# Second attention: value pieces split from the PSUM bank by ScalarE and VectorE, no longer by GpSimd from an fp32 copy

**Profile.** One profiled execution on the slowest core, in us unless ns is written; L12 is line 12 of the kernel. 1 busy time (PEld: TensorE's weight loads), 2 busy tenths in 40 slices (PEclk: granted clock), 3 DMA queues, 4 the chain that ended last, 5 costly groups with the idle time before them and its releaser, 6 DMA issues. The chain is left out here.

```text
span 679.5 us, 13724 instructions; the slowest of 8 cores (674.5 to 679.5 us)
## 1 busy us (share of the span) xinstructions
PE 634.2 (93%) x4706; PEld 341.2 (50%) x4706; DVE 538.0 (79%) x1230; ACT 491.0 (72%) x1363; POOL 276.4 (41%) x397
## 2 busy tenths in 40 slices
PE   5679999999999897999999999999999999999777
PEld 4334322443322354555566655556655556556535
DVE  4379999888888584898889888888788888997556
ACT  2379999899999764786776767776676777766424
POOL 3002224234433002966543255554255555564204
PEclk9799999999999997999999999999999999999879
DMA  5226840000000001000000000010000000010000
GB/s 108 78 63 140 236 98 1 1 3 2 2 1 0 1 2 37 0 1 1 1 1 1 1 2 0 5 29 1 1 2 1 1 1 1 1 36 5 1 1 17
DMA packets 25723, 15.10 MB, mean 22 GB/s; under 512 B 14387, under 2 KB 23477, under 8 KB 25526
## 3 DMA queue, kind: packets, MB, share of 16 engines
q1 hardware_dynamic: 25654, 14.22, 8.8%
HBM read 10.67 MB, written 0.26 MB: 16 GB/s over the span
## 5 line engine op out<-in xcount | busy, mean ns | idle before, releaser
L802 ACT ACTIVATE a_e<-a_score,a_neg_max 128x256 f32<-128x256 f32 (+1 forms) x416 | 189.4, 540 | 20.0 <-DVE a_neg_max L910 19.9
L1558 ACT ACTIVATE a_eT<-a_bank 128x512 f16<-128x512 f32 (+1 forms) x256 | 129.1, 515 | 83.1 <-PE a_bank L1445 83.0
L1681 DVE TENSOR_TENSOR a_eT<-a_bank,a_eT 128x512 f16<-128x512 f32 (+1 forms) x256 | 147.5, 586 | 41.2 <-ACT a_eT L1558 38.2
L1660 POOL TENSOR_SCALAR a_e<-a_e,a_recip 128x1601 f32<-128x1601 f32 x64 | 102.8, 1606 | 158.3 <-DVE a_recip L1713 158.2
L910 DVE TENSOR_REDUCE a_neg_max<-a_score 128x2 f32<-128x512 f32 (+1 forms) x208 | 134.4, 679 | 34.6 <-PE a_score L699 33.7
L1460 PE MATMUL a_score<-ctx,a_qA 128*128 128x512 f16 (+1 forms) x768 | 151.6, 333 | 0.8 <-DVE a_qA L1678 0.8
L1703 DVE TENSOR_SCALAR_CACHE_REDUCE a_e<-a_score,mask_fill 128x1024 f32<-128x1024 f32 (+1 forms) x128 | 134.0, 1047 | 3.0 <-PE a_score L1460 2.5
L1445 PE MATMUL a_bank<-ident,a_e 128*128 128x128 f32 (+1 forms) x832 | 132.7, 278 | 1.2 <-DVE a_eT L1681 1.1
L1445 PEld LDWEIGHTS a_bank<-ident,a_e 128*128 128x128 f32 (+1 forms) x832 | 98.3, 140 | 35.8 <-issue 10.4
L802 ACT ACTIVATION_READ_ACCUMULATOR a_e<-a_score,a_neg_max 128x1 f32 (+1 forms) x416 | 113.6, 273 | 0.0
L1573 ACT ACTIVATE a_e<-a_e,a_least 128x1601 f32<-128x1601 f32 x64 | 104.1, 1627 | 2.9 <-DVE a_least L1709 2.8
(11 more groups left out here) (221 smaller groups left out, 677.0 us busy)
## 6 DMA issues: line engine op xcount, KB each, us to landing
a_k_op<-a_k_parts SPq DMA_DIRECT2D x28, 100.1 KB, 2.2
a_mask_i<-in_mask_BxSxS_ik SPq DMA_DIRECT2D x2, 1089.0 KB, 10.1
a_mask_i<-in_mask_BxSxS_ik SPq DMA_DIRECT2D x2, 512.0 KB, 6.3
a_ctx_rows<-in_ctx SPq DMA_DIRECT2D x2, 512.0 KB
a_wkv_in<-in_L_xattn_Wkv SPq DMA_DIRECT2D x1, 1024.0 KB
a_ctx_rows<-in_ctx SPq DMA_DIRECT2D x2, 256.0 KB, 4.2
a_wq_in<-in_L_xattn_Wq SPq DMA_DIRECT2D x1, 512.0 KB
a_w_e_in<-in_L_ffn_ew SPq DMA_DIRECT2D x1, 512.0 KB
```

The costliest lines, as they stand in the source:

```text
L802: ex = nc.scalar.activation(e[n % SLOTS][0:r, i, :], score[w % SCORES][0:r, i % 2, :], ACT.Exp, bias=neg_max[n % SLOTS][0:r, i:i + 1], acc ...
L1558: nc.scalar.activation(hi, src, ACT.Copy, scale=1.0 / A_SCALE if j[0] == "q" else 1.0).then_inc(s_hi, 1)
L1660: nc.gpsimd.tensor_scalar(x, x, recip[u % SLOTS][:, 0:1], SCALE, ALU.mult, ALU.mult).then_inc(s_norm, 1)
L1681: ins = nc.vector.tensor_tensor(lo, src, hi, ALU.subtract)
```

**Starting point.**

| What | Value |
|---|---|
| median of 3 runs | 681.86 us (679.87 to 682.24) |
| profiled execution, its own time | 681.29 us |
| span of its slowest core | 679.5 us (cores 674.5 to 679.5) |
| TensorE busy | 634.2 us, 93% |
| VectorE busy | 538.0 us, 79% |
| ScalarE busy | 491.0 us, 72% |
| GpSimd busy | 276.4 us, 41% |

**Task.**

```python
kv = context @ Wkv
k, v = jnp.split(kv, 2, axis=-1)
q = x @ Wq
q, k, v = (_split_heads(q), _split_heads(k), _split_heads(v))
dots = jnp.einsum('bhnd,bhmd->bhnm', q, k) * SCALE
dots = dots - (1.0 - mask.astype(jnp.float32))[:, None, :, None] * MASK_NEG
attn = jax.nn.softmax(dots, axis=-1)
out = jnp.einsum('bhnm,bhmd->bhnd', attn, v)
out = out.transpose(0, 2, 1, 3).reshape(b, n, h * d)
return out @ Wout + bout
```

**Patch.** ScalarE writes the fp16 high part of a value piece straight from the bank to its place, and VectorE subtracts it from the bank for the low part, as both already do for t and q. The bank is free after VectorE instead of after ScalarE's copy. The fp32 copies `v_in`, GpSimd's `split_v` and their two semaphores go. The wait that keeps values of the second batch entry from overwriting those still in use moves from GpSimd to ScalarE, and the weighted sums wait for VectorE's count. The order of jobs on TensorE is the same.

```diff
-    jobs = Jobs([(j, "act" if j[0] == "v" else "dve") for j in order], BANKS)
-    split = [j for j in order if j[0] not in "vy"]
-    v_jobs = [j for j in order if j[0] == "v"]
+    jobs = Jobs([(j, "dve") for j in order], BANKS)
+    split = [j for j in order if j[0] != "y"]
...
-        v_in = [sb(f"v_in{i}", [P, BANK]) for i in range(2)]
...
-                    pe.wait_ge(s_v, v_jobs.index(("v", b, p // (HP // 2), NT - 1)) + 1)
+                    wait_emptied(pe, ("v", b, p // (HP // 2), NT - 1))
...
+            if j[0] == "v":
+                _, _, half, t = j
+                r = KT[t][1]
+                return [x[0:r, t, half * BANK:(half + 1) * BANK] for x in v] + [bk_[0:r, :]]
...
+                if j[0] == "v" and j[1]:
+
+                    act.wait_ge(s_pv, (j[1] - 1) * HP + (HP // 2) * (j[2] + 1))
...
-            def copy_v(j):
-                act.wait_ge(s_filled, jobs.filled(j))
-                n = v_jobs.index(j)
-                if n >= 2:
-
-                    act.wait_ge(s_v, n - 1)
-                r = KT[j[3]][1]
-                nc.scalar.activation(v_in[n % 2][0:r, :], bank[jobs.bank(j)][0:r, :], ACT.Copy).then_inc(s_emptied["act"], 1)
-
...
                 for j in todo:
                     if j in split:
                         high(j)
-                    if j in v_jobs:
-                        copy_v(j)
...
-            def split_v(j):
-
-                _, b, half, t = j
-                n, r = v_jobs.index(j), KT[t][1]
-                wait_emptied(pool, j)
-                if b:
-
-                    pool.wait_ge(s_pv, (b - 1) * HP + (HP // 2) * (half + 1))
-                src = v_in[n % 2][0:r, :]
-                hi, lo = (x[0:r, t, half * BANK:(half + 1) * BANK] for x in v)
-                nc.gpsimd.tensor_scalar(hi, src, 1.0, 1.0, ALU.mult, ALU.mult).then_inc(s_vhi, 1)
-                pool.wait_ge(s_vhi, n + 1)
-                nc.gpsimd.tensor_tensor(lo, src, hi, ALU.subtract).then_inc(s_v, 1)
...
-                for j in steps[u + 1]:
-                    if j[0] == "v":
-                        split_v(j)
```

More of the change, by code:

```diff
@@ L1348, in cross_attention_1 @@
         s_filled = sem("bank_filled")
-        s_emptied = {who: sem("bank_emptied_by_" + who) for who in ("act", "dve")}
-        s_vhi = sem("v_hi_ready")
-        s_v = sem("v_parts_ready")
+        s_emptied = {"dve": sem("bank_emptied_by_dve")}
         s_hi = sem("hi_part_ready")
@@ L1583, in _ @@
             for j in lead_in:
-                {"v": copy_v, "q": high}[j[0]](j)
+                high(j)
             for s, todo in enumerate(steps):
@@ L1653, in _ @@
             done.up()
-            for j in lead_in + steps[0]:
-                if j[0] == "v":
-                    split_v(j)
             for u in range(UNITS):
@@ L1687, in add_to_resid @@
                                                op0=ALU.mult, op1=ALU.add).then_inc(s_emptied["dve"], 1)
-                dve.wait_ge(s_emptied["dve"], jobs.emptied(("y", b))[1] if b < B - 1 else len(order) - len(v_jobs) + 1)
+                dve.wait_ge(s_emptied["dve"], jobs.emptied(("y", b))[1] if b < B - 1 else len(order) + 1)
                 x = sh.resid[:, b * QT:(b + 1) * QT, :]
```

**Predicted.** TensorE was taken to bound the second attention's repeated step. Early steps losing 2 us, less a little won at the start, gave about 1.5 us slower: 683.3 us, between 680 and 688, with 0.70 for within half a per cent.

**Effect.** About level: a run takes 0.36% more time than it did.

| What | Before | After |
|---|---|---|
| median of 7 runs each | 681.37 us | 683.67 us |
| ratio, with its 95% interval | | 1.0036 (1.0022 to 1.0050) |
| profiled execution, its own time | 681.29 us | 683.94 us |
| VectorE busy | 538.0 us | 559.2 us |
| ScalarE busy | 491.0 us | 490.6 us |

A forecast was written before the change was run, and what follows sets the result against it.

The forecast's parts named there:

- About forty pieces for next to nothing: Second attention's steady part: TensorE bounds the step and VectorE idles 0.94 us against 0.69, so about forty value pieces cost almost nothing.
- the forecast 0.4: Steady step with a value piece: the third transposed piece slips by about 0.4 us, taken up by the 0.66 us gap.
- The price of a subtraction, 0.69 us and 31 us in all: VectorE gains 45 subtractions from a bank, 689 ns each by the nearest twin, together 31 us.
- The strongest way to slower: Steady part: banks come free late, VectorE works in order, 40 steps lose 0.2 us each, 8 us: 690 us; slower overall 0.23.
- The loop of some five steps by 0.4 us each, 2 us: Before the weighted sums: the loop minimum, exponential, pieces, minimum grows about 0.4 us in each of some five steps, 2 us.
- The start, where a small gain was allowed for: Start of the second attention: it may win a little without GpSimd's work, taking the 2 us loss to about 1.5 us.
- GpSimd's relief: GpSimd loses all its splitting, which TensorE doesn't wait for; only the start may win a little, no separate size given.

**Why the prediction came out right, and where its sum was off.**

**The main cause.** The kernel went from 681.37 to 683.67 us because VectorE's added subtraction of a value piece delays the row minimum that the next exponential waits for, in the steps before the weighted sums begin. The traces lose 2.9 us up to the eighth exponential and nothing after it. Those steps are a loop of waits between VectorE and ScalarE, and TensorE idles in them, 0.60 us in the later ones before the change. An extra VectorE subtraction of the same form and length in those places of the kernel before, with the bank freed as early as ever and GpSimd splitting as ever, made the stretch from the first to the eighth exponential 34.03 us long; it is 31.64 before the change and 34.06 after it. With only the 11 early pieces (those before the weighted sums begin) copied by ScalarE and split by GpSimd again, the kernel took 680.56 us against 680.70 for the kernel before, measured beside it.

**About forty pieces for next to nothing: right, though they are 34.** The reason given was that TensorE bounds the steady step and that VectorE idles 0.94 us in it, more than the 0.69 us of a subtraction. From the eighth to the last exponential the trace shows 315.39 us after and 315.38 before, with TensorE busy throughout; 33 pieces lie there, and the step of the remaining one grew by 0.03 us. With one more subtraction of about 0.9 us behind each of the 34, a plain step grew from 5.60 to 5.88 us and the stretch by 7.2 us, which fits the room as the reason. The third transposed piece slipped by 0.23 us rather than the forecast 0.4, and the longer gap took that up: 0.45 us of the 0.94 is left.

**The price of a subtraction, 0.69 us and 31 us in all: right by the record, too high for what it takes.** The pieces' subtractions lasted 0.68 us each, but VectorE's busy time rose by 21 us, not 31, and one reason is in the lines: records that follow one another at once overlap by 0.08 us, so that such a subtraction takes 0.60 us from its start to the next. By the same count a gap of 0.28 us holds 0.37. So the slip of the third piece is 0.60 less 0.37, and not 0.69 less 0.28.

**The strongest way to slower, a bank that comes free too late, 690 us: it didn't come.** The bank held until a tiny VectorE instruction, without the subtraction's work, lengthened the start and the early steps by 0.6 us together and the late ones by nothing. The trace of that run shows VectorE waiting for ScalarE's copy (0.83 us on core 0 before the first exponential, where it had waited 0.74 us for TensorE, and 0.32 us in the step after it, where it had not waited) and no wait of TensorE for a value piece's bank in these places: even this 0.6 us shows as VectorE's order, not as the bank.

**The loop of some five steps by 0.4 us each, 2 us: the mechanism was right, the size too large.** The third to the sixth step grew by 0.36, 0.24, 0.22 and 0.22 us, 1.0 us together (1.4 with the second step). VectorE's subtraction fills a gap in which it had waited for ScalarE's rounding, and only what sticks out of the gap is lost: from ScalarE's rounding of the second transposed piece to VectorE's start on the scores' second half it was 2.19 us before and is 2.41 now. That 0.22 us is the difference of 0.60 and 0.37 again.

**The start, where a small gain was allowed for: the term that failed.** It lost 1.8 us: 0.48 up to the first exponential, 1.00 and 0.35 in the two steps after. The forecast priced no subtraction in the start, but seven of the 11 early pieces stand there, five up to the first exponential and one in each of the two steps. VectorE took its instructions in the order in which they were issued. Before the first exponential two subtractions (1.25 us) now stand between the two halves of the scores, where it had idled 0.74 us. In the first step it used to take the scores' second half 0.08 us after the reciprocal; now a value piece stands in between, whose rounding ScalarE does only after an exponential, and the half starts 1.09 us after the reciprocal. Of that delay 0.48 us was waiting (the size that the tiny instruction alone produced) and about 0.52 the work. GpSimd's relief, which the forecast counted on, brought no net gain: from the first to the eighth exponential the kernel with the extra subtraction and GpSimd still splitting was as fast (34.03 against 34.06 us); only up to the first exponential was it slower than the new kernel, by 0.34 us, with 0.29 us of waiting for ScalarE behind GpSimd.

The forecast was 1.5 us slower; the medians show 2.3 us and the traces 2.9. That it came so near is luck in part: the loop was priced 1 us too high and the start more than 2 us too low, and these errors offset one another in part.

**What to carry to other kernels.**

Idle time of an engine is room only where another engine bounds the step. In the filling steps of this pipeline the same instruction lay on the loop and cost between 0.2 and 1.0 us a step where it cost nothing later, so price ramp and steady part apart, and count the pieces in each. When work moves to an engine that runs its instructions in the order issued, ask what it now stands in front of, and whose result it has to wait for there. A new wait in the trace isn't yet a cause: TensorE's 0.27 us for the bank went away in a run that was just as slow.

**What the runs showed of the hardware.**

A VectorE subtraction of 128x512 from PSUM took 0.67 to 0.69 us on core 2 of every run, whatever GpSimd did. The same size with both inputs in SBUF took between 0.68 and 1.93 us beside GpSimd, and GpSimd's rounding of a value piece went from 0.62 to 1.04 us in the median beside it. One occurrence, on both timelines, in the run whose added subtraction read SBUF alone:

```profile
298.70 1.60 POOL L1662 TENSOR_SCALAR a_e<-a_e,a_recip 128x1601 f32<-128x1601 f32 x1 [2.04 <-DVE a_recip L1724]
...
299.41 1.43 DVE L1691 TENSOR_TENSOR a_yb<-w_out,ctx 128x512 f16<-128x512 f32 x1
...
300.26 1.05 POOL L1618 TENSOR_SCALAR v<-a_v_in 128x512 f16<-128x512 f32 x1
```

VectorE's instruction begins during GpSimd's normalisation, which ends at 300.30, and ends 0.54 us after that (300.84). GpSimd's next one begins at 300.26 and ends 0.47 us after VectorE's. Each looks as if it had waited for the other to finish: in this run and in the one with one more late subtraction, VectorE's instruction ended 0.52 to 0.55 us after the normalisation that it fell into, whether 1.39 us of that were left at its start (1.93 us long) or 0.29 us (0.82 us long). The Trainium skill's page "SBUF — State Buffer", section "Who interferes with whom", says that a VectorE instruction with two SBUF inputs contends with a GpSimd instruction that reads SBUF, as an exclusive lock, and that one with at most one SBUF input outside the two-port modes does not. The trace agrees: 1.43 us with two such inputs, 0.69 us with one.
